# Residual additions moved into PSUM by identity products, in a decoder layer with a serial recurrence

## What was changed

Five edits:

- First block: x of the chunk is added to the attention's output by one more product, identity times x, in the same PSUM accumulation (`residual_x`; for the first chunk ahead of the attention product, for others one step behind it). `residual1` goes, `stats2` and `norm2` read PSUM, and `residual_bias` moves from GpSimd to VectorE and reads PSUM.
- Last chunk, second block: `x2bo` is put into PSUM by an identity product at step 115 (`residual_state`), `state_out` accumulates on it, `stats3` and `centre3` read PSUM, and `copy_state` copies x3 to SBUF later. The other chunks keep `residual2`.
- Quantisation scale: `xc3` gets one more column that holds 1e-30, constants are folded, and `scale_max` goes.
- The first layernorm of the second chunk moves from GpSimd (one operation) to ScalarE (two).
- The second half of the third chunk's `down` moves from step 127 behind the last chunk's `state_out`, and its `residual3` behind `clamped_max`; fillers are cut from 4 to 2 in the prologue and from 12 to 9 in the tail.

```diff
         def norm2(eng, s):
-            normalise(eng, s, 1, x2[s.p][0:s.n], xn2[s.p][0:s.n])
+            normalise(eng, s, 1, ps_x[0:s.n, 0:D], xn2[s.p][0:s.n])
...
         def centre3(eng, s):
             wait(eng, s_norm[2], norm_at(s, "mean"))
-            eng.tensor_scalar(xc3[s.p][0:s.n], x3[s.p][0:s.n], mv[2][s.p][0:s.n, 0:1], None, ALU.subtract)\
+            src = ps_f[0:s.n, 0:D] if s is LAST else x3[s.p][0:s.n]
+            eng.tensor_scalar(xc3[s.p][0:s.n, 0:D], src, mv[2][s.p][0:s.n, 0:1], None, ALU.subtract)\
                 .then_inc(s_xn[2], 1)
...
@@ GpSimd
-                pool.tensor_tensor(ve[k][s.p][0:n], mv[k][s.p][0:n, 1:2], eps[0:n], ALU.add).then_inc(s_norm[k], 1)
+                if k == 2:
+                    pool.tensor_scalar(ve[k][s.p][0:n], mv[k][s.p][0:n, 1:2], LN_EPS, (Q_MIN / 127.0) ** 2, ALU.add, ALU.mult)\
+                        .then_inc(s_norm[k], 1)
+                else:
+                    pool.tensor_tensor(ve[k][s.p][0:n], mv[k][s.p][0:n, 1:2], eps[0:n], ALU.add).then_inc(s_norm[k], 1)
...
-                (rstd, FIRST, 0), (retention_decay,), (mix_weights_before, 0), (rstd, SECOND, 0), (norm1, pool, SECOND),
+                (rstd, FIRST, 0), (mix_weights_before, 0), (retention_decay,), (rstd, SECOND, 0), (negated_mean, SECOND),
...
@@ ScalarE
+            def norm1_second():
+                n, p = SECOND.n, SECOND.p
+                act.wait_ge(ld_x[SECOND.c], 16)
+                act.wait_ge(s_nmean, 1)
+                act.activation(x_second[0:n], xin[0:n, SECOND.c, :], ACT.Identity, bias=nmean[p][0:n, 0:1])\
+                    .then_inc(s_centred, 1)
+                act.wait_ge(s_centred, 1)
+                act.wait_ge(s_norm[0], norm_at(SECOND, "root"))
+                act.activation(xn1[p][0:n], x_second[0:n], ACT.Copy, scale=rs[0][p][0:n, 0:1]).then_inc(s_xn[0], 1)
...
-                (scaled_first, 2, 1), (mix_weights_now, 0), (evac_k, FIRST), (mix_weights_now, 1),
+                (scaled_first, 2, 1), (mix_weights_now, 0), (evac_k, FIRST), (norm1_second,),
...
-                (evac_k, SECOND), (evac_inp, FIRST), (evac_gate, FIRST),
+                (evac_k, SECOND), (mix_weights_now, 1), (evac_inp, FIRST), (evac_gate, FIRST),
...
@@ VectorE
-            def residual1(s):
+            def stats2(s):
                 wait(dve, pe_att, s.c + 1)
-                wait(dve, s_x2bo, s.c - 1)
-                dve.tensor_tensor(x2[s.p][0:s.n], xin[0:s.n, s.c, :], ps_x[0:s.n, 0:D], ALU.add).then_inc(s_x2, 1)
+                stats(s, 1, ps_x[0:s.n, 0:D])
+            def residual_bias(s):
+                if s.c == 0:
+                    dve.wait_ge(ld_bo, 16)
+                wait(dve, pe_att, s.c + 1)
+                dve.tensor_tensor(x2bo[0:s.n, s.c], ps_x[0:s.n, 0:D], bo[0:s.n], ALU.add).then_inc(s_x2bo, 1)
...
+            def copy_state(s):
+                dve.tensor_copy(x3[s.p][0:s.n], ps_f[0:s.n, 0:D]).then_inc(s_x3, 1)
...
             def stats3(s):
-                wait(dve, s_x3, s.c + 1)
-                stats(s, 2, x3[s.p][0:s.n])
+                if s is LAST:
+                    dve.wait_ge(pe_wx, NCH)
+                    stats(s, 2, ps_f[0:s.n, 0:D])
+                else:
+                    wait(dve, s_x3, s.c + 1)
+                    stats(s, 2, x3[s.p][0:s.n])
...
-                dve.tensor_scalar(amd[p][0:n], am3[p][0:n], 1.0 / 127.0, TINY, ALU.mult, ALU.max).then_inc(s_amd, 1)
...
-                dve.reciprocal(ramc[s.p][0:s.n], amd[s.p][0:s.n]).then_inc(s_ramc, 1)
+                dve.reciprocal(ramc[s.p][0:s.n], am3[s.p][0:s.n]).then_inc(s_ramc, 1)
...
-                dve.scalar_tensor_tensor(out=qs[p][0:n], in0=rs[2][p][0:n], scalar=127.0 / Q_MIN, in1=ramc[p][0:n],
+                dve.scalar_tensor_tensor(out=qs[p][0:n], in0=ramc[p][0:n], scalar=127.0, in1=rs[2][p][0:n],
                                          op0=ALU.mult, op1=ALU.min).then_inc(s_qs, 1)
...
-                (-15, residual1), (-14, stats2), (-12, on_dve(norm2)), (-10, retained),
+                (-14, stats2), (-13, residual_bias), (-12, on_dve(norm2)), (-10, retained),
...
-                (26, hidden_max, 2), (26, hidden_max, 3), (27, hidden_scales), (27, hidden_clamped), (31, residual3),
+                (26, hidden_max, 2), (26, hidden_max, 3), (27, hidden_scales), (27, hidden_clamped),
...
-                (residual2, LAST), (stats3, LAST), (centre3, dve, LAST), (absmax3, LAST), (scale_max, LAST), (invert_max, LAST),
-                (scale_x, LAST), (quantise_x, LAST), (clamped_max, LAST), (hidden_last, LAST, 0),
+                (stats3, LAST), (centre3, dve, LAST), (absmax3, LAST), (invert_max, LAST),
+                (scale_x, LAST), (quantise_x, LAST), (clamped_max, LAST), (residual3, CHUNKS[-2]), (copy_state, LAST), (hidden_last, LAST, 0),
...
@@ TensorE
+            def residual_x(s):
+                wait(pe, s_kvr[0], 1)
+                last = pe.matmul(ps_x[0:s.n, 0:D], ident[0:s.n, 0:s.n], xin[0:s.n, s.c, :], start=(s.c == 0),
+                                 stop=(s.c > 0))
+                if s.c:
                     last.then_inc(pe_att, 1)
...
+            def residual_state(s):
+                wait(pe, s_x2bo, s.c + 1)
+                wait(pe, s_xqT, s.c)
+                pe.matmul(ps_f[0:s.n, 0:D], ident[0:s.n, 0:s.n], x2bo[0:s.n, s.c], start=True, stop=False)
...
-                last = project_tokens(ps_f, wx, states[s.p], s, k)
+                last = project_tokens(ps_f, wx, states[s.p], s, k, start=(s is not LAST and k == 0))
...
-                (-17, att_out, 0), (-16, att_out, 1), (-11, norm2_T), (-9, inp_mm, 0), (-8, inp_mm, 1),
+                (-17, att_out, 0), (-16, att_out, 1), (-15, residual_x), (-11, norm2_T), (-9, inp_mm, 0), (-8, inp_mm, 1),
...
-                (31, down, 1),
...
-            weight_sums = [(14, weight_total, 0, 2), (17, weight_total, 2, 3)]
+            alone = [(14, weight_total, 0, 2), (17, weight_total, 2, 3), (115, residual_state, LAST)]
...
-                + [(first_kvr, 0), (first_kvr, 1), (first_kvr, 2), (norm1_T, SECOND), (keep_warm, 4 * WARM_N)]
+                + [(first_kvr, 0), (first_kvr, 1), (first_kvr, 2), (residual_x, FIRST), (norm1_T, SECOND), (keep_warm, 2 * WARM_N)]
...
-                (state_out, LAST, 0), (state_out, LAST, 1), (keep_warm, 12 * WARM_N, ps_rec[0]), (xq_T, LAST),
+                (state_out, LAST, 0), (state_out, LAST, 1), (down, CHUNKS[-2], 1), (keep_warm, 9 * WARM_N, ps_rec[0]), (xq_T, LAST),
```

More of the change, by code:

```diff
@@ L218, in decoder_layer @@
         x2bo = sb("x2bo", [P, NCH, D])
-        xn1, x2, xn2, x3, xc3, ot = (pair(sb, n, [P, D]) for n in ("xn1", "x2", "xn2", "x3", "xc3", "ot"))
+        xn1, xn2, x3, ot = (pair(sb, n, [P, D]) for n in ("xn1", "xn2", "x3", "ot"))
+        xc3 = pair(sb, "xc3", [P, D + 1])
+        x_second = sb("x_second", [P, D])
         st, mv, ve, rs = ([pair(sb, f"{n}{k}", [P, w]) for k in range(3)]
@@ L231, in decoder_layer @@
         xqm, xqT = pair(sb, "xqm", [P, D], F16), pair(sb, "xqT", [P, H, P], BF16)
-        am3, amd, amc, ramc, qs, sgh, hsc = (
-            pair(sb, n, [P, 1]) for n in ("am3", "amd", "amc", "ramc", "qs", "sgh", "hsc"))
+        am3, nmean, amc, ramc, qs, sgh, hsc = (
+            pair(sb, n, [P, 1]) for n in ("am3", "nmean", "amc", "ramc", "qs", "sgh", "hsc"))
         th = pair(sb, "th", [P, UW])
@@ L254, in decoder_layer @@
         s_sgh, s_hsc, s_dq = sems("s_sgh", "s_hsc", "s_dq")
-        s_amd, s_hcap = sems("s_amd", "s_hcap")
+        s_hcap = sem("s_hcap")
+        s_nmean, s_centred = sems("s_nmean", "s_centred")
         s_ab, s_prep, s_ahi, s_alo = sems("s_ab", "s_prep", "s_ahi", "s_alo")
@@ L333, in hidden_bank, with xq_bank @@
             return (*ps_gu, ps_a, ps_x)[u] if s is LAST else ps_gu[u % 2]
+        def xq_bank(s):
+            return ps_rec[LAST.p] if s is LAST else ps_f
         def quarter(t, q):
@@ L458, in _ @@
             pool.memset(amh[:, UNITS:], TINY)
+            for i in range(2):
+                pool.memset(xc3[i][:, D:], TINY)
             for k in SETS:
@@ L477, in rstd, with negated_mean @@
                 wait(pool, s_norm[k], norm_at(s, "mean"))
-                pool.tensor_tensor(ve[k][s.p][0:n], mv[k][s.p][0:n, 1:2], eps[0:n], ALU.add).then_inc(s_norm[k], 1)
+                if k == 2:
[3 more added lines that the diff above has]
+                    pool.tensor_tensor(ve[k][s.p][0:n], mv[k][s.p][0:n, 1:2], eps[0:n], ALU.add).then_inc(s_norm[k], 1)
                 wait(pool, s_norm[k], norm_at(s, "eps"))
                 pool.tensor_tensor(rs[k][s.p][0:n], ve[k][s.p][0:n], nhalf[0:n], ALU.pow).then_inc(s_norm[k], 1)
+            def negated_mean(s):
+                wait(pool, s_norm[0], norm_at(s, "mean"))
+                pool.tensor_scalar(nmean[s.p][0:s.n], mv[0][s.p][0:s.n, 0:1], -1.0, 0.0, ALU.mult, ALU.add)\
+                    .then_inc(s_nmean, 1)
             def gate_scales(s):
@@ L548, in gate_y @@
```

(57 more changed lines are left out.)

13 lines of the change are left out of this document (5 added, 8 removed).

## The computation

```python
def _L0_attn_ref(x, ...):          # RWKV: k, v, r products, a scan over positions, output product
    ...
    return einsum('btc,dc->btd', sr * wkv, W_output)

def step(carry, xs):               # second block: a gated recurrence over the 128 positions
    r, state = carry
    r = decay * r + kt * vt
    retained = (qt * r).reshape(B, D)
    inp = retained @ Wi.T + bi
    gate = sigmoid(inp @ Wg.T + bg)
    state = tanh((gate * state + (1.0 - gate) * inp) @ A.T + inp @ Bm.T)
    return (r, state), state @ Wo.T + bo

def _act_quant(x):                 # third block: quantised gate, up and down products
    scale = 127.0 / clip(max(abs(x), axis=-1), 1e-05)
    return clip(round(x * scale), -128.0, 127.0) / scale

x = x + attn(layernorm(x))
x = x + xattn(layernorm(x), ctx, ctx)
x = x + down(silu(gate(q(layernorm(x)))) * up(q(layernorm(x))))
```

## Baseline

| | value |
|---|---|
| time, median of 3 runs | 170.97 us (170.28 to 171.56) |
| profiled execution: its time | 171.34 us |
| profiled execution: span of the slowest core | 168.3 us (167.8 to 168.3 over 8 cores) |
| PE busy | 152.4 us, 91% |
| DVE busy | 125.9 us, 75% |
| ACT busy | 83.2 us, 49% |
| POOL busy | 59.3 us, 35% |
| granted TensorE clock | 1.0 in seven cores, 0.997 in one |
| chain that ended last | PE 66%, DVE 21%, ACT 4%, issue 4% |

### Its profile

One profiled execution on the slowest core, in us unless ns is written; L12 is line 12 of the kernel. 1 busy time (PEld: TensorE's weight loads), 2 busy tenths in 40 slices (PEclk: granted clock), 3 DMA queues, 4 the chain that ended last, 5 costly groups with the idle time before them and its releaser, 6 DMA issues.

```text
span 168.2 us, 5728 instructions; the slowest of 8 cores (167.8 to 168.3 us)
## 1 busy us (share of the span) xinstructions
PE 152.4 (91%) x2251; PEld 118.4 (70%) x2251; DVE 125.9 (75%) x533; ACT 83.2 (49%) x300; POOL 59.3 (35%) x142
## 2 busy tenths in 40 slices
PE   0498679999999998999999999999999999999883
PEld 0386356887698977978998898669976666557441
DVE  4779585889786698999987898796765467755493
ACT  3564633866366787653344753323362433147241
POOL 4744481524155667952172853030203100000300
PEclk9999999999999999999999999999999999999998
DMA  4999970000000000000000000000000000000000
GB/s 74 264 297 336 359 269 0 2 6 0 4 0 6 4 0 4 2 4 0 4 2 4 4 0 4 31 4 2 4 0 4 6 31 4 0 6 30 1 0 31
DMA packets 3338, 7.57 MB, mean 45 GB/s; under 512 B 496, under 2 KB 1648, under 8 KB 2928
## 3 DMA queue, kind: packets, MB, share of 16 engines
q1 hardware_dynamic: 3312, 7.22, 13.8%
HBM read 6.69 MB, written 0.52 MB: 43 GB/s over the span
## 4 chain that ended last, share of the span: by engine, by line
PE 66%; DVE 21%; ACT 4%; issue 4%; DMA 1%; POOL 1%; DVEq 0%; ACTq 0%; POOLq 0%
PE ps_rec L1165 17%; PE ps_rec L1186 14%; PE ps_rec L1191 8%; PE ps_a L1244 6%; PE ps_x L1204 5%; PE ps_rec L1294 4%; PE ps_gu L1336 2%; DVE rec L982 2%; PE ps_f L1210 2%; DVE gs_hi L801 2%; PE ps_x L1376 2%; DMA xin<-in_x 1%; DVE st L909 1%; PE ps_x L1210 1%; DVE gs_lo L805 1%
## 5 line engine op out<-in xcount | busy, mean ns | idle before, releaser
L1165 PE MATMUL ps_rec<-warm 128*128 128x376 f16 (+1 forms) x243 | 66.2, 347 | 0.0
L598 ACT ACTIVATE ps_ring<-ps_rec 128x8 f32<-128x8 f32 x127 | 20.6, 162 | 61.1 <-PE ps_rec L1191 57.6
L1186 PEld LDWEIGHTS ps_rec<-gs_hi,a_hi 128*128 128x128 f16 x508 | 31.7, 96 | 19.7 <-DVE gs_hi L801 16.1
L1186 PE MATMUL ps_rec<-gs_hi,a_hi 128*128 128x4 f16 x508 | 42.7, 169 | 1.6 <-DVE gs_hi L801 1.3
L1186 PE MATMUL ps_rec<-gs_hi,a_lo 128*128 128x4 f16 x508 | 41.3, 167 | 0.0
L801 DVE SCALAR_TENSOR_TENSOR gs_hi<-tau,ps_ring 128x8 f16<-128x8 f32 x127 | 21.2, 167 | 21.8 <-ACT ps_ring L598 20.5
L1186 PEld LDWEIGHTS ps_rec<-gs_hi,a_lo 128*128 128x128 f16 x508 | 32.8, 97 | 0.1
L1191 PE MATMUL ps_rec<-gs_lo,a_hi 128*128 128x4 f16 x508 | 32.8, 169 | 0.0
L805 DVE TENSOR_TENSOR_SCAN gs_lo<-ps_ring,gs_hi 128x24 f16<-128x24 f32 x127 | 26.2, 206 | 4.3
L1165 PEld LDWEIGHTS ps_rec<-warm 128*128 128x128 f16 x243 | 20.9, 97 | 8.3
L1191 PEld LDWEIGHTS ps_rec<-gs_lo,a_hi 128*128 128x128 f16 x508 | 21.3, 97 | 0.0
(11 more groups left out here) (200 smaller groups left out, 279.3 us busy)
## 6 DMA issues: line engine op xcount, KB each, us to landing
w_in<-in_gate SPq DMA_DIRECT2D x1, 1024.0 KB, 10.2
w_in<-in_up SPq DMA_DIRECT2D x1, 1024.0 KB, 12.6
w_in<-in_down SPq DMA_DIRECT2D x1, 1024.0 KB, 15.2
xin<-in_x SPq DMA_DIRECT2D x4, 128.0 KB, 10.0
cin<-in_ctx SPq DMA_DIRECT2D x1, 512.0 KB, 6.7
out<-ot SPq DMA_DIRECT2D x4, 128.0 KB, 1.8
wk<-in_wk SPq DMA_DIRECT2D x1, 256.0 KB, 4.1
wv<-in_wv SPq DMA_DIRECT2D x1, 256.0 KB, 5.2
```

Source lines behind the costliest of these rows:

```text
L598: act.activation(state, halves(ps_rec[s.p], s)[:, :, k * B:(k + 1) * B], ACT.Tanh, scale=1.0 / PRE_SCALE).then_inc(s_state, 1)
L1165: pe.matmul(spare[:, 0:w], warm[:, 0:P], warm[:, 0:w], start=not add, stop=True, skip_group_check=add)
L1186: pe.matmul(out(m), w[:, k2, m * P:(m + 1) * P], gs_hi[q][:, :, k2, 2], start=False, stop=False, skip_group_check=True)
```

## Timing with the edit

The kernel now needs 1.0% more time.

The changed kernel is slower: 172.17 us against 170.09 us before (medians of 14 runs each), ratio 1.0104, 95% interval 1.0081 to 1.0128. The ratio, unlike the medians, is formed from undisturbed (fast) runs alone, so it is not the quotient of the medians.

A forecast was written before the change was run, and what follows sets the result against it. Bound by a serial prologue, 127 recurrence steps paced by TensorE and its filler matmuls, and a serial tail. From 170.97 us, less 0.3 (prologue) and 0.75 (tail), steps net zero: 169.9, stated as 169.8 us; range 168.8 to 170.9.

The forecast's parts named there:

- The loop of steps: The 127 recurrence steps: savings of 0.2 us at most on VectorE against about 0.25 us at step 115, net zero.
- VectorE loses one addition per chunk and gains another ... 0.2 us at most: Recurrence steps: VectorE swaps one addition per chunk for another and loses the scale operation, saving 0.2 us at most.
- The identity products: Recurrence steps: the last chunk's product joins a gate product of 0.49 us at step 115, overfilling it by about 0.25 us.
- The read of PSUM: Tail: reading operands from PSUM may cost 0.05 us.
- The scale: Scale operation removed: 0.1 us counted in the tail; among the steps, part of VectorE's 0.2 us at most.
- The strongest way to slower: Recurrence steps: moved bias addition, PSUM reads and fuller TensorE slots delay VectorE's two operations by 0.1 us in some 20 steps: 171.9 us.
- The tail: After the last step: residual addition gone, half of the down product moved, scale operation gone, PSUM reads dearer; net gain 0.75 us.
- The residual addition's 0.46 us: Tail: the residual addition goes, saving 0.42 us, or 0.46 us with the hand-over.
- the moved down product: Tail: half of the down product, which held up the last state's product, moves behind it, saving 0.25 us.
- The prologue: Before the first step: first residual addition leaves the path, 0.45 us with hand-over, less 0.15 us; net gain 0.3 us.
- 0.15 us off the gain for the identity product: Prologue: identity product of about 0.5 us against 0.31 us of TensorE idle time, so 0.15 us is given back.

## Afterwards

### Why the prediction was wrong

The forecast was 169.8 us, 0.7% faster, with 168.8 to 170.9 us as range; the kernel became 1% slower, 172.17 us against 170.09 us.

**The main cause** is that work was put into recurrence steps that had no room for it. The loop of steps, which the prediction put at net zero, grew by 1.9 us, from 125.4 to 127.3 us on every core. With the first block's residuals of chunks 2 to 4 put back and the last state's identity product moved to a step of fillers, the loop took 125.4 us again and the kernel 0.9997 times the time before. Half of the growth is one move: the bias addition, which VectorE now does 13 steps before a chunk starts, in steps 19, 51 and 83. Put alone into the kernel before, it made the loop 1.0 us longer (126.4 us) and the kernel 1.0080 times as long, by 0.33 us in each of these three steps; with VectorE freed of it in the changed kernel, the three steps fell back.

**The step that failed: "VectorE loses one addition per chunk and gains another ... 0.2 us at most".** That sentence, which made the loop's net zero, balances sums over the loop. In a chain of steps a piece is worth what it adds in its own step. The addition that went had stood in steps (17, 49, 81) where VectorE was still in time for the tanh: at step 49 of the kernel before, on core 0, it began at 76.40 us for 0.42 us, the tanh at 76.52 us, and the operand that needs the tanh followed at 76.73 us, 0.21 us behind it, as in steps without the addition. Taking it away gave nothing. The addition that came was put into steps where VectorE was already full (at 51 and 83 with a gate operation and a maximum of 0.4 us each, at 19 with three small operations and two of the weight rounding), and all that it hung over, 0.33 us, was paid three times. Beforehand this could be read in the timeline of before around steps 51 and 83: two operations of 256 columns between one operand and the next, and no idle time.

**The identity products.** The prediction priced the one of the last state, at step 115, at 0.25 us; it was 0.31 us, and moving it by two steps brought the loop to 127.0 us. It did not look for those of the first block: at step 17 the identity product falls on the transposes of the next chunk and the product of the weight totals, and the step became 0.31 us longer with VectorE's operand in time (0.19 us behind the tanh); at step 49 it falls on transposes, 0.09 us; at step 81 it cost nothing. Together 0.7 us, of which a third was in the sum.

**The read of PSUM.** The prediction allowed 0.05 us for it, in the tail alone. The second normalisation (`norm2`) went from 0.41 to 0.54 us, and steps 52 and 84 paid 0.12 to 0.13 us each. They kept it when the bias addition was taken away, so it is the normalisation's own. The same operation at step 20 paid nothing: from SBUF it had taken 0.58 us there, beside GpSimd's conversion of weights, and from PSUM it took 0.52 us.

**The scale.** Its removal gave 0.18 us at step 39 and nothing at the other chunks. Step 41 became 0.11 us longer: VectorE's scan took 0.85 us there instead of 0.68 us, now beside GpSimd's conversion of weights (0.3 us of overlap), which before had ended as the scan began. Both differences stayed in the kernel that kept only the first chunk's identity product, the shorter scale and the tail; which of these shifted GpSimd was not tested.

**The strongest way to slower** that the prediction gave named the right mechanism, the moved bias addition and PSUM reads delaying VectorE's operations of the step, and gave 171.9 us for it. It spread a guess of 0.1 us over 20 steps, where the bias addition cost 0.33 us in three steps and the second normalisation 0.12 us in two, and the chance given to slower by over 1% was 0.08. That its total came near the measured time is luck, two wrong factors that made up for each other; and its weight was far too small.

**The tail** was forecast at 0.75 us and gave 0.56 us. The residual addition's 0.46 us came in full. Of the 0.25 us for the moved down product only 0.05 us came: the last step was filled up with fillers in its place (0.75 us of them, from 0.18 us before the last tanh on), and the last state's product queued behind these. From the centring to the quantised rows the tail gained 0.06 us: the scale's 0.19 us less what the centring lost by reading PSUM, 0.48 us instead of 0.35 us. That is what the prediction had for the two together (0.1 less 0.05 us).

**The prologue** gave 0.3 us on the average of the 8 cores, as forecast (first tanh 27.59 to 27.27 us), but the time is set by the slowest core, and that gained only 0.13 us, 27.89 to 27.76 us. The prediction had read TensorE's idle time of 0.31 us before the attention product from one core, and taken 0.15 us off the gain for the identity product. On five cores after, the attention product began 0.14 to 0.15 us after the end of its operand, as on every core before; on cores 7, 2 and 0 it began 0.28, 0.60 and 0.68 us after it. On core 0 TensorE was still at fillers:

```profile
16.47 0.64 DVE L386 TENSOR_TENSOR yT<-numg,rec 128x256 f32<-128x256 f32 x1
...
17.79 1.03 PE L1238 MATMUL ps_x<-wo,yT 128*128 128x256 f32 x4
```

while on core 1 it followed at once:

```profile
16.29 0.63 DVE L386 TENSOR_TENSOR yT<-numg,rec 128x256 f32<-128x256 f32 x1
...
17.06 1.10 PE L1238 MATMUL ps_x<-wo,yT 128*128 128x256 f32 x4 [0.31 <-DVE yT L386]
```

On core 7, the slowest, this was the smaller part. There ScalarE waited 4.41 us for the gate weights, did its weight sums late, and then still had a piece of 0.90 us in front of the evacuation of the recurrence's input products, a piece that the change had moved there from the early prologue. The evacuation began 0.68 us after the product's end:

```profile
19.24 0.42 ACT L715 ACTIVATE w_abs<-w_in 128x256 f32<-128x256 f32 x1 [4.41 <-DMA w_in<-in_gate]
...
21.70 1.13 PE L1232 MATMUL ps_x<-ret,wi 128*128 128x128 f32 x8 [0.35 <-DVE ret L1029]
...
22.71 0.90 ACT L618 ACTIVATE w_now<-wv,cols 128x256 f32<-128x256 f32 x2
23.51 0.60 ACT L698 ACTIVATE inp<-ps_x,cols 128x128 f32<-128x128 f32 x2
```

On the other seven cores after, and on all eight before, it began 0.03 to 0.04 us after the product's end, and ScalarE's weight sums, which wait for the gate weights, began at 17.6 to 18.7 us.

The normalisation on ScalarE was given no cost. Put alone, with the orders that came with it, into the kernel before, it made no measurable difference (0.9986, 0.9958 to 1.0014), but late cores became more frequent: the slowest core was 1.0 us or more behind the median core in 4 of 12 executions of the changed kernel, in 2 of 10 of the kernel before with this one edit, and in none of 40 of the kernel before. That it adds to the time of the changed kernel is likely, and not shown: in the kernel whose loop was as before, taking it out gave 0.9966 (0.9933 to 1.0000) times the time before, leaving it in 0.9997 (0.9969 to 1.0024).

**What stays open.** The three parts of the span add up to about 1.0 us (-0.3, +1.9 and -0.56), and the measured loss is 1.8 us (1.0104 times 170.09). The median span of the slowest core says nearly the same as the three parts: 169.75 us for the changed kernel against 168.6 us for the kernel before (taken with the experiments), so 1.15 us. The rest lies outside the spans: an execution's time was 1.7 to 3.6 us longer than the span of its slowest core, and this differs from execution to execution of the same kernel; its cause was not looked into. Judged by the spans, what the change gained outside the loop does show: with the loop as before the slowest core's median span was 168.0 us against 168.6 us, and with the normalisation back on GpSimd as well 167.9 us against 168.7 us.

### What to carry to other kernels

Where one engine's serial steps are the chain and other work is slotted between them, price a moved operation by the step that it leaves and the step that it enters, never by the totals: at each, read how long after its releaser the chain's own operation begins, and what stands ahead of it. In this kernel an addition in a step with slack was free and its removal worth nothing; in a full step it cost its whole overhang, once per chunk. And when a program runs on several cores, look at the slack of a wait on every core, since only the slowest counts, and do not put work that waits for a transfer, or that queues behind such work, ahead of the critical chain in an engine's order.

### What was not expected of the hardware

- In the prologue the same eight fp32 products (the receptance product, 128x128 each) took 1.06 us on core 1 and 1.92 us on core 0 of one execution of the changed kernel, with a granted clock of 1.00 on both in the stretches 7 to 11 and 11 to 14 us; before, core 7 took 1.06 us and core 0 1.92 us. The identity product of the first chunk took 0.60 us on core 1 and 0.99 us on core 0. The key product, the first such group of eight, took 2.04 to 2.05 us on all cores of both kernels, so the cores differ in when the products become fast. In the changed kernel the three cores on which the receptance product took 1.91 to 1.92 us are the three on which the attention product was late; in the kernel before, two cores had 1.91 and 1.92 us and no delay. What decides the moment was not tested.

```profile
10.38 1.06 PE L1257 MATMUL ps_gu<-x_mix,wr 128*128 128x128 f32 x8
...
11.28 0.60 PE L1293 MATMUL ps_x<-xin,ident 128*128 128x256 f32 x2
```

```profile
10.72 1.92 PE L1257 MATMUL ps_gu<-x_mix,wr 128*128 128x128 f32 x8
...
12.43 0.99 PE L1293 MATMUL ps_x<-xin,ident 128*128 128x256 f32 x2
```

- Of VectorE's operations that moved to a PSUM operand, only those of one tensor and scalars became longer: normalisation 0.41 to 0.54 us and centring 0.35 to 0.48 us, the addition of two tensors 0.41 us from either memory. The statistics took 0.40 us from SBUF and 0.43 us from PSUM in the loop, and 0.43 us from either in the prologue and the tail.
- VectorE's operations became longer beside GpSimd in some places: the normalisation from SBUF took 0.57 to 0.58 us at step 20 of the kernel before, beside weight conversions on GpSimd for all but 0.1 us, and 0.41 us where GpSimd was idle. In the prologue, beside 0.32 us of another GpSimd operation, it stayed at 0.41 us. From PSUM it took 0.52 to 0.54 us in all these places. So at step 20 the read of PSUM cost nothing, and at steps 51 and 83 it cost 0.13 us.
